# A bf16 copy of the second FFN weight in DRAM, written early and loaded later

**Trace summary.** How to read it: one execution, slowest core, us unless ns; L and a number is a source line. 1 busy time by engine, 2 the same in 40 slices (tenths; PEclk the granted TensorE clock), 3 DMA queues, 4 the chain that set the end, 5 groups by cost and what they waited for, 6 DMA issues and landing times.

```text
span 1689.6 us, 23992 instructions; the slowest of 8 cores (1681.6 to 1689.6 us)
## 1 busy us (share of the span) xinstructions
PE 1523.9 (90%) x7888; PEld 630.3 (37%) x7888; DVE 757.3 (45%) x1426; ACT 641.1 (38%) x1081; POOL 125.5 (7%) x124
## 2 busy tenths in 40 slices
PE   2567799999999989999999999994799999999998
PEld 0222233333333333333333333342344444444443
DVE  2465655555555645555555555430013333333333
ACT  1235456565565445655555555541310000000000
POOL 2011011010110111101101010010000000000000
PEclk8678999999999999999999999997899999999999
DMA  9952122121221222212212112249454244424421
GB/s 186 165 100 75 38 72 92 63 75 63 81 95 63 75 81 94 76 64 75 101 63 76 63 67 96 65 112 184 151 197 159 106 174 175 172 90 162 176 85 51
DMA packets 35638, 175.73 MB, mean 104 GB/s; under 512 B 3984, under 2 KB 4000, under 8 KB 33088
## 3 DMA queue, kind: packets, MB, share of 16 engines
q1 hardware_dynamic: 32400, 117.98, 19.8%
q0 software_dynamic: 3120, 56.22, 14.2%
HBM read 129.61 MB, written 67.11 MB: 116 GB/s over the span
## 4 chain that ended last, share of the span: by engine, by line
PE 70%; DVE 11%; issue 5%; DMA 4%; ACT 4%; ACTq 4%; DVEq 2%; POOL 0%; SPq 0%; POOLq 0%
PE FB L433 16%; PE YS L493 13%; PE SS L493 13%; PE DQ L349 6%; PE YS L391 4%; PE DK L339 4%; PE SS L372 3%; PE DQ L410 3%; DMA hs<-sb_hst 3%; ACTq L503 3%; PE YS L396 2%; PE DQ L433 2%; DVE sb_qn L637 2%; ACT sb_E L528 2%; DMA sb_wq<-wq 2%
## 5 line engine op out<-in xcount | busy, mean ns | idle before, releaser
L433 PE MATMUL FB<-sb_ln3T,sb_w 128*128 128x512 bf16 x1856 | 441.5, 381 | 15.6 <-ACT sb_hst L544 12.7
L528 ACT ACTIVATE sb_E<-SS 128x1024 bf16<-128x1024 f32 x280 | 285.5, 1020 | 116.4 <-PE SS L372 116.1
L544 ACT ACTIVATE sb_hst<-FB,sb_b1f 128x512 bf16<-128x512 f32 x232 | 159.4, 687 | 311.3 <-PE FB L433 277.1
L433 PEld LDWEIGHTS FB<-sb_ln3T,sb_w 128*128 128x128 bf16 x1856 | 173.9, 98 | 222.4 <-issue 35.8
L502 ACT ACTIVATE sb_st<-sb_st,sb_epsc 128x1 f32<-128x1 f32 x128 | 36.9, 288 | 444.5 <-DVE sb_st L775 425.7
L349 PE MATMUL DQ<-sb_wq,sb_lnT 128*128 128x512 bf16 x512 | 124.9, 389 | 9.9 <-DMA sb_wq<-wq 9.9
L391 PE MATMUL YS<-sb_E,sb_VR 128*64 128x512 bf16 x560 | 114.9, 406 | 15.5 <-DVE sb_yT L677 15.5
L627 DVE TENSOR_REDUCE sb_st<-sb_sq 128x8 f32<-128x512 bf16 (+1 forms) x96 | 57.0, 594 | 150.3 <-ACT sb_sq L515 150.3
L667 DVE TENSOR_TENSOR sb_E<-sb_E,sb_masks 128x1024 bf16<-128x1024 bf16 x112 | 77.2, 689 | 105.3 <-ACT sb_E L528 104.0
L372 PE MATMUL SS<-sb_qT,sb_KT 64*128 64x512 bf16 x560 | 110.8, 392 | 8.4 <-ACT sb_E L528 8.4
L770 DVE TENSOR_TENSOR sb_w<-SS,sb_w 128x512 f32<-128x512 f32 x32 | 22.1, 691 | 210.8 <-PE SS L493 114.4
(11 more groups left out here) (77 smaller groups left out, 1530.5 us busy)
## 6 DMA issues: line engine op xcount, KB each, us to landing
hs<-sb_hst SPq DMA_DIRECT2D x64, 512.0 KB, 3.2
sb_xa<-x SPq DMA_DIRECT2D x32, 512.0 KB, 5.9
sb_xr<-x SPq DMA_DIRECT2D x32, 512.0 KB, 6.6
sb_w<-w POOLq DMA_DIRECT2D x8, 2048.0 KB, 46.6
x1s<-sb_xr SPq DMA_DIRECT2D x32, 512.0 KB, 2.7
sb_hb<-hs POOLq DMA_DIRECT2D x4, 4096.0 KB, 17.1
sb_w<-hs POOLq DMA_DIRECT2D x4, 4096.0 KB, 17.1
sb_w<-x1s SPq DMA_DIRECT2D x32, 512.0 KB, 4.4
```

What stands on the lines that cost most here:

```text
L433: ins = e.matmul(f_bank(f)[:, :], w1[:, off:off + 128], ln3T[sup % 2][:, c * 512:(c + 1) * 512], start=(c == 0), stop=(c == 7))
L528: e.activation(E[n % 3][:, :], SS[:, :], AF.Exp, scale=0.125).then_inc(S["a_exp"], 1)
L544: e.activation(hst[b % 2][:, (f % 4) * 512:(f % 4) * 512 + 512], f_bank(f)[:, :], AF.Relu, bias=b1f[:, m:m + 1]).then_inc(S["a_f"], 1)
```

**Old kernel.**

| what | before |
| --- | --- |
| median of 3 runs (lowest, highest) | 1694.55 us (1692.09, 1762.3) |
| profiled execution: its time | 1691.61 us |
| profiled execution: span of the slowest core (all cores) | 1689.6 us (1681.6 to 1689.6) |
| TensorE matmul busy | 1523.9 us, 90% of the span |
| VectorE busy | 757.3 us, 45% |
| ScalarE busy | 641.1 us, 38% |
| GpSimd busy | 125.5 us, 7% |
| bytes moved by DMA | 175.73 MB |
| HBM read, written | 129.61 MB, 67.11 MB |
| chain that ended last: TensorE, VectorE, DMA | 70%, 11%, 4% |

**Task.**

```python
x = x + _layernorm(_L0_attn_ref(_layernorm(x), Wq, Wkv, Wproj))   # 16 heads, 4 kv heads, window 512
x = x + _layernorm(_L0_ffn_ref(_layernorm(x), w1, b1, w2, b2))
def _L0_ffn_ref(x, w1, b1, w2, b2):
    h = jax.nn.relu(jnp.einsum('bsd,dw->bsw', x, w1) + b1)
    return jnp.einsum('bsw,wd->bsd', h, w2) + b2
```

**Patch.** Eight DMAs on the GpSimd queue, one in each of slots 10 to 17, read an eighth of w2 from DRAM as fp32 and write it as bf16 to a DRAM tensor of its own. The four loads into SBUF read that copy and cast nothing. Two of them are issued in the last attention slot and two in the slot after, where it was one and three.

```diff
+W2_SLOT = 10
...
+    w2b_d = nc.dram_tensor("w2b", [128, 32768], BF16, kind="Internal").ap()
...
+            def w2_cast(i):
+                e.dma_start(out=w2b_d[:, i * 4096:(i + 1) * 4096],
+                            in_=w2_d[:, i * 4096:(i + 1) * 4096]).then_inc(S["d_w2b"], 16)
+
             def w2_part(i):
                 e.dma_start(out=w2[:, i * 8192:(i + 1) * 8192],
-                            in_=w2_d[:, i * 8192:(i + 1) * 8192]).then_inc(S["d_w2"], 16)
+                            in_=w2b_d[:, i * 8192:(i + 1) * 8192]).then_inc(S["d_w2"], 16)
...
                 if i + 2 < NTILES:
                     ln1_out(i + 2)
+
+                if W2_SLOT <= i < W2_SLOT + 8:
+                    w2_cast(i - W2_SLOT)
                 if i == NTILES - 1:
 
                     e.wait_ge(S["p_q"], 2 * NTILES)
                     e.wait_ge(S["p_t2"], 2 * NTILES)
+                    e.wait_ge(S["d_w2b"], 128)
                     w2_part(0)
+                    w2_part(1)
                 if 1 <= i <= NTILES:
                     x1_add(i - 1)
                 if i == NTILES:
 
                     e.wait_ge(S["p_pj"], 2 * NTILES)
-                    for q in range(1, 4):
-                        w2_part(q)
+                    w2_part(2)
+                    w2_part(3)
```

More of the change, by code:

```diff
@@ L80 @@
 SEMS = (
-    "d_c", "d_cs", "d_wkv", "d_wq", "d_wp", "d_w1", "d_w2", "d_b2",
+    "d_c", "d_cs", "d_wkv", "d_wq", "d_wp", "d_w1", "d_w2", "d_w2b", "d_b2",
     "d_xa0", "d_xa1", "d_xr0", "d_xr1", "d_xr2", "d_x1w0", "d_x1w1", "d_x1w2", "d_h0", "d_h1",
```

**Estimate beforehand.** TensorE was taken to bound the kernel nearly everywhere, but not after attention, where it waits for spills. Saving 18 of 35 us there, less 0 to 3 us for the casts, gave 1676 us, range 1662 to 1691.

**Effect.** Run time went down by 1.4%.

| | before | after |
| --- | --- | --- |
| median (lowest, highest) | 1693.32 us (1691.22, 1762.3) of 4 runs | 1668.63 us (1667.18, 1700.38) of 4 runs |
| profiled execution: its time | 1691.61 us | 1667.18 us |
| its span, slowest core | 1689.6 us (core 7) | 1665.6 us (core 1) |
| its spans, all cores | 1681.6 to 1689.6 us | 1662.0 to 1665.6 us |
| TensorE matmul busy | 1523.9 us | 1519.2 us |

The ratio of after to before is 0.9855, 95% interval 0.9833 to 0.9878: about 24.6 us faster. The ratio leaves out the slow executions (1762.3 and 1700.38 us); in the second of them one die shows a lower granted clock than the other.

A forecast was written before the change was run, and what follows sets the result against it.

The forecast's parts named there:

- the tail loses about 35 us: After attention, beside FFN1: TensorE waits while output buffers go to DRAM, plus 5 us at low clock; about 35 us lost.
- the loads left in the tail need 34 us: After attention: two bf16 quarters of w2 and the hidden block need about 34 us, where before about 60 us went by.
- the first spill's delay halves with the row length: After attention: rows read shrink from 32 to 16 KB, delay from 22 to 11 us, first stall from 19 to about 7.
- the second stall stays at 8 to 9 us: ScalarE's later wait after attention: the hidden block's rows stay as they are and come sooner, leaving about 8 to 9 us.
- 17 us of the 35 remain: Both remaining stalls after attention with the clock's losses: 17 us of 35 stay, a saving of 18 us.
- the eight casts in the middle cost 0 to 3 us: During attention: casts of about 9 us each meet nearly idle DMA engines; other transfers absorb them, for 0 to 3 us lost.
- each cast might delay a transfer by more than attention hides: During attention: 11 us delay per cast, half hidden, costs 44 us, giving 1720 us; slower by over 2% had chance 0.04.
- the rows of a spill take turns with the rows of the load: On the DMA engines after attention: if spills alternate with rows of w2, halving those rows halves the 22 us delay.

**Why the prediction was right, and which term failed.**

The changed kernel took 1668.63 us where 1676 was forecast, and saved 24.6 us where 18 were.

The main cause: at the end of attention, FFN1's output buffers go to DRAM while three quarters of the second weight and the first hidden block are being loaded, and TensorE stands until the buffers are free. The change cut that loss from 35.8 us (30.2 of waits, 5.6 at a low clock) to 11.5 us (8.8 and 2.7). It did so in two ways, both shown by runs. The weight's rows went from 32 KB of fp32 to 16 KB of bf16, which brought the first spill from 25.6 to 15.3 us; with the old loads merely cut into 16 KB rows the kernel took 1684.09 us for 1691.17, and with the new loads joined into 32 KB rows it took 1676.09 us where the change alone would be at 1666.6 there (0.9855 of 1691.17). And fewer bytes in the tail ended the backlog at 1169 in place of about 1195 us, so that the spill issued at 1161.4 us meets only its last 7.5 us. The bytes have a run too: the old loads in 16 KB rows (12 MB read) took 1684.09 us, the copy loaded at the same place in rows of the same length (6 MB) 1674.8 us. These two differ in the first quarter as well, which the last attention slot loads; no core of either waits for a spill there. Step by step, then: shorter rows 7.1 us, half the bytes 9.3 us, one more quarter moved out of the tail about 8.2 us (to the 1666.6), together the 24.6.

Point by point:

- That the tail loses about 35 us, all on the critical path: right, 35.8 us.
- That the loads left in the tail need 34 us: right; from the first issue at 1134.3 us to the hidden block's landing at 1168.9 us it was 34.6.
- That the first spill's delay halves with the row length, 22 to 11 us, and the first stall falls to about 7 us: right in kind; the delay was 12.1 us (15.3 less 3.2) and the stall 8.9. By the forecast's own terms the stall should have been 8 (19.2 less 11.2), not 7.
- That the second stall stays at 8 to 9 us because the hidden block's rows stay at 32 KB and come sooner: this is the term that failed. It was 1.7 us on ScalarE and none on TensorE, and the slow groups after it went too. The spill in question was issued at 1161.4 us, 7.5 us before the block landed at 1168.9, and took 8.4 us; the four groups that fill the other buffer take 6.9 us (four times 1.73), so little was left to wait for. The forecast had the 34 us of loading and the length of a stall, and did not set the end of the one against the issue of that spill. The run with the copy but with one quarter early and three late shows the forecast stall: there the spill was issued 14.5 us before the block landed and took 14.8 us, ScalarE stood 8.03 us, and the kernel took 1674.8 us.
- That 17 us of the 35 remain, the clock included: the sum is too low for its own stalls. 7 and 8 to 9 us leave 1 to 2 us for the clock, which had 5 us with two stalls before, and no reason is given. The clock took 2.7 us with one stall left, and an estimated 4.2 in the run that has both stalls (groups of 3.42, 3.57 and 1.80 for 1.73 us, transposes of 1.02 for 0.45). So these terms were too small by 2 and 1 us and hid a part of the 8 to 9 us that did not come; that 1676 lies as near as it does to 1668.63 is partly luck.
- That the eight casts in the middle cost 0 to 3 us: right, and at the lower end; the loop between 358 and 698 us took 339.66 us with them and 339.68 us without. Each cast was longer than the 9 us forecast, 12.2 to 13.9.
- That each cast might delay a transfer by more than attention hides, for 1720 us: not so, by the same two loop times.

That the rows of a spill take turns with the rows of the load was used in the forecast as an assumption. The Trainium skill has such a rule for packets on the page "DMA: Bandwidth & Descriptors", section "Queues, rings and completion order": each DMA engine goes round its queues packet by packet and drains a whole packet before it switches. The trace agrees: while the first spill was under way the queues of spills and loads started 177 packets each before, and 141 and 144 after, a packet of the loads being about one row, and the spill's delay followed the weight's rows in both directions.

The parts nearly add. Two and two quarters without the copy saved 10.1 us, the copy without the move 16.4, which makes 26.5, and both together 24.6; the intervals reach about 2.5 to 3.8 us to either side, so a difference is not shown.

**What to carry to other kernels.**

When a small transfer that something waits for shares the DMA engines with a large one, look at the large one's row length as well as its bytes: cutting rows from 32 to 16 KB alone took a 22 us spill to 14 us. A load that must come late is best made small beforehand, where the DMA engines are at 1 or 2 tenths; here an extra 8.4 MB read and 8.4 MB written in that stretch cost nothing that could be measured. To price what is left, lay the end of the backlog against the issue times of the transfers that it delays: a spill issued 14.5 us before the end cost a stall of 8.03 us, one issued 7.5 us before it 1.69 us.

**What the runs showed of the hardware.**

- With loads that cast fp32 to bf16 the full DMA engines wrote 168 to 180 GB/s, with loads from a bf16 source 329 to 343, spills included. With the loads counted as read it is 319 GB/s beside the first spill before (twice 2.64 MB and 0.65 in 18.58 us) and 316 after (2.10 and 0.51 MB in 8.28 us), so nothing shows that the cast itself costs time. A bf16 quarter of w2 landed in 10.4 us in the last attention slot, the fp32 one in 17.1 us.
- With both queues full their packets went one for one (177 and 177, 144 and 141, 146 and 146, 160 and 160), and a packet of the loads was about a whole row, up to 32 KB. One turn took an estimated 1.68 us with rows of 32 KB read and 0.92 us with 16 KB.
- The first spill of the tail took 19.1 to 25.8 us beside 32 KB rows and 12.8 to 15.8 us beside 16 KB rows, of fp32 and of bf16 alike; the cast itself made no difference to it.
- After the stalls of 19.1 us (before) and 8.8 us (after) on TensorE the granted clock stood at 0.50 while the next group ran (1161 to 1166.5 and 1151 to 1156.7 us), the lower of its two levels, 1.2 GHz, and that group took 3.57 us for 1.73; from 1168.6 and 1158.8 us it was at 1.00 again. The waits of 8.8, 9.4 and 19.1 us in these two traces cost 2.7 to 3.0 us more than themselves, the wait of 1.71 us nothing more. In the run with two and two fp32 quarters a wait of 3.13 us had a group of 3.45 us behind it.
